# First layer norm shared by ScalarE and VectorE, and a first projection unit taken by halves of the tokens

### What is the reference?

```python
def _layernorm(x, axis=-1, eps=1e-05):
    m = jnp.mean(x, axis=axis, keepdims=True)
    v = jnp.var(x, axis=axis, keepdims=True)
    return (x - m) / jnp.sqrt(v + eps)
...
x = x + _L0_attn_ref(_layernorm(x, axis=-1), ...)   # q, k, v = hidden @ W + b, all heads
x = x + _L0_xattn_ref(_layernorm(x, axis=-1), ctx_4096, ...)
x = x + _L0_ffn_ref(_layernorm(x, axis=-1), ...)
```

### What does the change do?

The statistics of tiles 0 and 1 go on to their variances before those of tile 2 are taken. Tiles 0 and 2 are normalised on ScalarE, as scale times x plus a bias, where VectorE makes the bias (minus mean times the reciprocal root); tiles 1 and 3 stay on VectorE. VectorE copies out the high part of tile 0, ahead of normalising tile 3; ScalarE makes the other three. The first projection unit takes the eight matmuls on high tokens as two halves of 256 tokens, 16 matmuls in all, the first half after the high parts of tiles 0 and 1, the second after those of tiles 2 and 3; the four matmuls on the low tokens come last with 512 tokens each, as before. Transposes of all four tiles stay ahead of the unit in TensorE's order.

```diff
...
@@ -497,10 +501,32 @@
             for n in range(WARM_UP):
                 pe.matmul(p_flat[0][:, 0:P], ident[:], ones[:], start=True, stop=True)
             for t in range(NT):
-                pe.wait_ge(ln_done, t + 1)
+                pe.wait_ge(ln_done if t % 2 else ln_done_act, t // 2 + 1)
                 for c in range(NC):
                     mm = pe.transpose(acc[t][:, c * P:(c + 1) * P], xin[:, t, c * P:(c + 1) * P], ident[:])
                 mm.then_inc(xt_ready, 1)
+
+            def first_unit():
+
+                hi, lo = parts(0)
+                pe.wait_ge(w_hi_done, 1)
+                pe.wait_ge(xt_hi_0, 1)
+                for g in range(2):
+                    pe.wait_ge(xt_hi, 1 + 2 * g)
+                    tk = slice(g * S, (g + 1) * S)
+                    for c in range(NC):
+                        pe.matmul(p_flat[2][:, tk], hi[:, c, :], xnt_hi[:, c, tk], start=(g == 0 and c == 0), stop=False,
+                                  skip_group_check=True)
+                    if g == 0:
+                        pe.wait_ge(w_lo_dve, 1)
+                    for c in range(NC):
+                        pe.matmul(p_flat[2][:, tk], lo[:, c, :], xnt_hi[:, c, tk], start=False, stop=False,
+                                  skip_group_check=True)
+                pe.wait_ge(xt_lo, NT)
+                for c in range(NC):
+                    mm = pe.matmul(p_flat[2], hi[:, c, :], xnt_lo[:, c, :], start=False, stop=(c == NC - 1),
+                                   skip_group_check=True)
+                mm.then_inc(proj_ready, 1)
 
             def project(i, r, before):
 
@@ -513,14 +539,7 @@
                 for c in range(NC):
                     pe.matmul(p_flat[2 + n], hi[:, c, :], xnt_hi[:, c, :], start=(c == 0), stop=False)
                     pe.matmul(p_flat[2 + n], lo[:, c, :], xnt_hi[:, c, :], start=False, stop=False)
-                    if not peeled(u, 0, 1):
-                        mm = pe.matmul(p_flat[2 + n], hi[:, c, :], xnt_lo[:, c, :], start=False,
-                                       stop=(c == NC - 1))
-                if peeled(u, 0, 1):
-                    pe.wait_ge(xt_lo, NT)
-                    for c in range(NC):
-                        mm = pe.matmul(p_flat[2 + n], hi[:, c, :], xnt_lo[:, c, :], start=False,
-                                       stop=(c == NC - 1))
+                    mm = pe.matmul(p_flat[2 + n], hi[:, c, :], xnt_lo[:, c, :], start=False, stop=(c == NC - 1))
                 mm.then_inc(proj_ready, 1)
 
             def sum_squares(sums, dst, n):
@@ -531,8 +550,8 @@
                                    start=True, stop=True)
                 mm.then_inc(ssq_ready, 1)
 
-            pe.wait_ge(xt_hi, NT)
-            for r in range(4):
+            first_unit()
+            for r in range(1, 4):
                 project(0, r, 0)
             with pe.Fori(1, NH // 4 - 1) as i:
                 for r in range(4):
@@ -742,8 +761,16 @@
 
             act.wait_ge(consts_made, 1)
             act.copy(ident_r[:], ident[:])
+
+            def normalise_x(t):
+                act.wait_ge(ln_shift, t // 2 + 1)
+                act.activation(xin[:, t, :], xin[:, t, :], ACT.Identity, scale=rstd[:, t:t + 1],
+                               bias=x_bias[:, t:t + 1]).then_inc(ln_done_act, 1)
+
+            normalise_x(0)
             weights_hi(0, 0, 0, 0)
-            for t in range(NT):
+            normalise_x(2)
+            for t in range(1, NT):
                 act.wait_ge(xt_ready, t + 1)
                 act.copy(xnt_hi[:, :, t * P:(t + 1) * P], acc[t][:].rearrange("p (c n) -> p c n", c=NC)
                          ).then_inc(xt_hi, 1)
@@ -1073,6 +1100,11 @@
                 done(n)
                 dve.tensor_scalar(vare[:, t:t + 1], mv[:, t, 1:2], EPS_LN, None, ALU.add).then_inc(ln_var, 1)
 
+            def x_shift(t):
+                dve.wait_ge(ln_rstd, t + 1)
+                dve.scalar_tensor_tensor(out=x_bias[:, t:t + 1], in0=mv[:, t, 0:1], scalar=-1.0,
+                                         in1=rstd[:, t:t + 1], op0=ALU.mult, op1=ALU.mult).then_inc(ln_shift, 1)
+
             def normalise_x(t):
                 dve.wait_ge(ln_rstd, t + 1)
                 dve.tensor_scalar(xin[:, t, :], xin[:, t, :], mv[:, t, 0:1], rstd[:, t:t + 1],
@@ -1082,18 +1114,20 @@
             st0 = x_stats(0)
             st1 = x_stats(1)
             ag0 = aggregate(0, st0)
+            ag1 = aggregate(1, st1)
+            x_variance(0, ag0)
+            x_variance(1, ag1)
             st2 = x_stats(2)
-            x_variance(0, ag0)
-            ag1 = aggregate(1, st1)
+            x_shift(0)
+            ag2 = aggregate(2, st2)
             st3 = x_stats(3)
-            x_variance(1, ag1)
-            ag2 = aggregate(2, st2)
-            normalise_x(0)
             x_variance(2, ag2)
             ag3 = aggregate(3, st3)
             normalise_x(1)
             x_variance(3, ag3)
-            normalise_x(2)
+            x_shift(2)
+            dve.wait_ge(xt_ready, 1)
+            dve.tensor_copy(xnt_hi[:, :, 0:P], acc[0][:].rearrange("p (c n) -> p c n", c=NC)).then_inc(xt_hi_0, 1)
             normalise_x(3)
 
             def weights_lo(i, r, before):
@@ -1109,7 +1143,7 @@
 
             weights_lo(0, 0, 0)
             for t in range(NT):
-                dve.wait_ge(xt_hi, t + 1)
+                dve.wait_ge(xt_hi if t else xt_hi_0, max(t, 1))
                 tt = slice(t * P, (t + 1) * P)
                 dve.tensor_tensor(xnt_lo[:, :, tt], acc[t][:].rearrange("p (c n) -> p c n", c=NC),
                                   xnt_hi[:, :, tt], ALU.subtract).then_inc(xt_lo, 1)
```

More of the change, by code:

```diff
@@ L166, in decoder_layer @@
         cb = here("cb", [P, NT], F32, small_at + 6016)
+        x_bias = here("x_bias", [P, NT], F32, pt_at)
         rsd = here("rsd", [P, NT], F32, small_at + 5632)
@@ L196, in decoder_layer @@
         ln_done = sem("ln_done")
+        ln_shift = sem("ln_shift")
+        ln_done_act = sem("ln_done_act")
+        xt_hi_0 = sem("xt_hi_0")
         xt_ready = sem("xt_ready")
```

### What did one profiled run look like?

One profiled execution on the slowest core, in us unless ns is written; L12 is line 12 of the kernel. 1 busy time (PEld: TensorE's weight loads), 2 busy tenths in 40 slices (PEclk: granted clock), 3 DMA queues, 4 the chain that ended last, 5 costly groups with the idle time before them and its releaser, 6 DMA issues.

```text
span 535.6 us, 9738 instructions
## 1 busy us (share of the span) xinstructions
PE 521.4 (97%) x3213; PEld 462.6 (86%) x3213; DVE 331.6 (62%) x696; ACT 354.8 (66%) x741; POOL 271.0 (51%) x228
## 2 busy tenths in 40 slices
PE   6999999999999999999999999999999999998997
PEld 5888888888888889999999999999999999986586
DVE  6254444266666667666666666666666666666855
ACT  3566666556666767767767776776777677677730
POOL 3344444364444446564646546464555646455440
PEclk8999999999999999999999999999999999999999
DMA  5444635232333221211222121121132412220002
GB/s 183 124 135 137 233 97 176 80 93 90 95 96 96 78 81 40 59 61 60 59 59 48 50 59 59 59 59 59 46 115 61 137 61 60 60 70 30 1 1 80
DMA packets 23494, 43.42 MB, mean 81 GB/s; under 512 B 3632, under 2 KB 3888, under 8 KB 23216
## 3 DMA queue, kind: packets, MB, share of 16 engines
q1 hardware_dynamic: 23472, 43.13, 26.7%
HBM read 41.03 MB, written 2.10 MB: 81 GB/s over the span
## 4 chain that ended last, share of the span: by engine, by line
PE 92%; DVE 4%; ACT 2%; DMA 1%; issue 0%; POOL 0%; SPq 0%; DVEq 0%
PE p_t L514 5%; PE p_v L593 5%; PE p_v L595 5%; PE p_t L515 5%; PE p_o L517 5%; PE p_o L515 5%; PE p_v L594 5%; PE p_o L514 5%; PE p_t L517 5%; PE acc L612 5%; PE acc L613 5%; PE acc L614 5%; PE p_t L579 5%; PE p_o L631 3%; PE p_o L633 3%; PE p_o L632 3%
## 5 line engine op out<-in xcount | busy, mean ns | idle before, releaser
L1102 DVE TENSOR_TENSOR w_lo<-raw,w_hi 128x512 fp32r<-128x512 f32 x64 | 44.2, 690 | 78.0 <-ACT w_hi L724 78.0
L969 POOL TENSOR_TENSOR wo_lo<-raw,wo_hi 128x512 fp32r<-128x512 f32 x31 | 40.1, 1293 | 100.5 <-ACT wo_hi L858 100.5
L724 ACT CAST w_hi<-raw 128x512 fp32r<-128x512 f32 x64 | 39.9, 623 | 67.6 <-PE p_t L517 30.3
L793 ACT ACTIVATE probs<-p_s,nbias,rq_t 128x256 f32<-128x256 f32 x128 | 71.3, 562 | 19.1 <-DVE nbias L1205 19.1
L593 PE MATMUL p_v<-w_hi,xnt_hi 128*128 128x256 f32 x256 | 77.2, 301 | 0.0
L595 PE MATMUL p_v<-w_hi,xnt_lo 128*128 128x256 f32 x256 | 72.3, 283 | 0.0
L594 PE MATMUL p_v<-w_lo,xnt_hi 128*128 128x256 f32 x256 | 72.2, 282 | 0.0
L951 POOL TENSOR_TENSOR acc_k<-acc_k,square 128x512 f32<-128x512 f32 x32 | 41.7, 1302 | 53.6 <-ACT square L739 53.6
L951 POOL TENSOR_TENSOR acc_q<-acc_q,square 128x512 f32<-128x512 f32 x32 | 43.5, 1360 | 40.2 <-ACT square L739 39.9
L842 ACT CAST pt_hi<-p_t 128x512 fp32r<-128x512 f32 x64 | 37.4, 584 | 38.8 <-PE p_t L579 38.8
L969 POOL TENSOR_TENSOR w_lo<-raw,w_hi 128x512 fp32r<-128x512 f32 x32 | 44.8, 1401 | 20.6 <-ACT w_hi L776 20.6
(11 more groups left out here) (275 smaller groups left out, 1487.0 us busy)
## 6 DMA issues: line engine op xcount, KB each, us to landing
raw<-in_wv SPq DMA_DIRECT2D x36, 256.0 KB, 2.6
raw<-in_wk SPq DMA_DIRECT2D x32, 256.0 KB, 2.6
raw<-in_wq SPq DMA_DIRECT2D x32, 256.0 KB, 2.6
raw<-in_wo SPq DMA_DIRECT2D x31, 256.0 KB, 2.6
ctx_f<-in_ctx SPq DMA_DIRECT2D x4, 512.0 KB, 3.6
xin<-in_x SPq DMA_DIRECT2D x4, 256.0 KB, 3.7
xb<-in_x SPq DMA_DIRECT2D x4, 256.0 KB, 6.1
ctx_kept<-ctx_k SPq DMA_DIRECT2D x1, 1024.0 KB, 5.1
```

The lines of the kernel that those rows point to most:

```text
L793: act.activation(probs[:, b, a, :], p_s[:, a, :], ACT.Exp, bias=nbias[:, b, a:a + 1], scale=rq_t[:, 2 * b + a:2 * b + a + 1], accum_out=rs ...
L969: pool.tensor_tensor(dst, raw[:, slot, :], hi, ALU.subtract).then_inc(w_lo_pool, 1)
L1102: dve.tensor_tensor(w_lo[:, n, 0:NC * DH], raw[:, r, :], w_hi[:, n, 0:NC * DH], ALU.subtract).then_inc(w_lo_dve, 1)
```

### How fast was the old version?

| what | before |
|---|---|
| median of 3 runs (lowest, highest) | 537.58 us (535.88, 537.9) |
| the profiled execution's own time | 537.49 us, span 535.6 us |
| TensorE (PE) busy | 521.4 us, 97% of the span |
| VectorE, ScalarE, GpSimd busy | 62%, 66%, 51% |
| chain that ended last | PE 92%, DVE 4%, ACT 2%, DMA 1% |
| PE busy in the first 13.40 us, mean granted clock there | 8.14 us, 0.87 |
| the same from 13.40 to 20.00 us | 6.60 us, 1.00 |

### Did it help?

New time over old: 0.9973, so close to no change.

The changed kernel takes 535.2 us, the median of 16 executions (534.42 to 537.15). The kernel before, beside it on the same chip, takes 536.33 us in 16 executions (535.7 to 539.68). The ratio is 0.9973 with a 95% interval of 0.9962 to 0.9984: faster by 0.27%, small but told apart from no change. The ratio is not that of the two medians, which are 1.13 us or 0.21% apart.

What follows compares the result with a forecast made beforehand. The prediction took TensorE, 97% busy, to bound the kernel, so an earlier second projection unit should count whole: 0.7 + 0.7 - 0.1 = about 1.3 us (0.25%) gained, giving 536.2 us, range 534.9 to 537.6.

Steps and rivals of the forecast that it cites:

- a shorter start reaches the end whole: Whole kernel: with TensorE 97% busy, the distance the second projection unit moves forward from 15.59 us should reach the end whole.
- the 12 transposes end 0.7 us earlier: TensorE, ahead of the first unit: 12 transposes start at about 8.4 rather than 9.08 and end near 11.2, 0.7 us gained.
- the clock only as a risk of the change: Start: granted clock falls for the earlier, more broken start, first unit's 3 us double, 539.3 us; slower given 0.03.
- the mean of 0.87: The granted clock's average over the first 13.4 us, named in the prediction's strongest way to the other side.
- Another 0.7 us less 0.1: First unit: halves remove the wait for ScalarE's last copy, 0.66 us with latencies; 16 matmuls take 1.9 us against 1.8.
- they end at 13.1 us: VectorE's four low parts, 2.48 us, begin near 10.6 and end near 13.1, when the 16 matmuls end: little or no wait.
- ScalarE's share as what lets the tiles come early: Ahead of the transposes: ScalarE normalises tile 0 at about 7.0 us while VectorE does tile 1, done at about 8.3.
- The spread of 2 us among three runs before: Measured time: the three runs before spread over 2 us, more than the gain; within 0.5% was given 0.9.
- The sum of 1.3 us: Whole kernel: 0.7 + 0.7 - 0.1 = about 1.3 us gained, 0.25%.

### Why was the prediction near in its size and wrong in a term?

The main cause of the measured 0.27% is a shorter chain in the first 14 us: executions at the full clock (a mean granted clock of 0.999 or more) gain 0.8 us (535.28 against 536.10 us). The larger part of it comes from VectorE's order, for with the statistics of tiles 0 and 1 finished ahead of those of tile 2, tile 0 normalised ahead of those of tile 3, and nothing else changed, the kernel took 535.86 us, at the full clock 0.5 to 0.7 us less than the kernel before. GpSimd's reciprocal root, which has 0.86 us of the chain before, is then off the chain. A second, smaller part is that fewer executions of the changed kernel had TensorE's clock fall during the start: 19 of 70 of the kernel before (12 on one chip, 7 on the other), 2 of 28 of the changed one. On the chip where both were sorted by clock, that gives another 0.5 us on average; that the change prevents falls is not shown.

- **That a shorter start reaches the end whole: right.** Span less the start of the second unit is 520.0 us before and 519.9 after, and 519.9 or 520.0 in each of the other six profiles.
- **That the 12 transposes end 0.7 us earlier: about right as a distance, wrong in its times.** The prediction let them run from 8.4 to 11.2 us, at the 2.84 us of the profile before. That length was read from an execution in which the granted clock had fallen to 0.50 at that very place. Without a fall and with the third tile landing at the same 6.04 us, in the kernel before with four more warm-up matmuls, they took 1.94 us and the second unit began at 14.73 us, not 15.59: 0.9 us was the clock. The prediction counted the clock only as a risk of the change, when it was a cost of the kernel before in that execution; it named the mean of 0.87 and did not ask which matmuls it had slowed. The length drops out of the 0.7 us itself: without a fall the transposes end at 10.61 us in the unchanged kernel and at 9.94 in the changed one, 0.67 apart, though the loads landed differently in the two.
- **Another 0.7 us less 0.1, as the first unit no longer waits for the copy of the last tile: the step that failed.** From the end of the transposes to the second unit it is 3.72 us in the unchanged kernel without a fall (10.61 to 14.33) and 3.53 in the changed one (9.94 to 13.47): about 0.2 us gained, not 0.6. The wait for the copy is gone, but 0.42 us of waiting came in behind it, for the four low parts of the tokens, which VectorE makes and the unit's last four matmuls read. I had forecast that they end at 13.1 us, just as the 16 matmuls ahead of those four do, so that they bring no wait or a short one. They do begin earlier, at 9.75 us for 10.6, but TensorE is earlier by more, as its transposes are not slowed (first matmul at 9.70 for 11.2), and VectorE's 2.47 us then outlast the 16 matmuls. With the first unit whole again and all else of the change kept, the ratio to before was 0.9976, against 0.9973 and 0.9977 for the full change: the halves' gain is not told apart from nothing.
- **ScalarE's share as what lets the tiles come early: not borne out.** With the new order and the halves, but all tiles normalised on VectorE, the kernel was 0.16 us slower than the changed one at the full clock (535.44 against 535.28 us), within the spread of either. ScalarE takes 0.81 us to normalise a tile and VectorE 0.52.
- **The spread of 2 us among three runs before, set against the gain as if it were mere noise: wrong.** Over 16 executions of each the gain stands clear of no change. Part of that spread is the clock, which the mean of each execution shows: a median of 536.56 us without a fall, 537.6 to 537.8 at 0.996 and 538.7 to 539.7 at 0.994 on one chip. But the executions without a fall spread over 2 us there as well (535.68 to 537.78).
- **The sum of 1.3 us against about 1.4 measured** (0.27% of 536.33; 1.1 by the medians) agrees by luck: at the full clock 0.8 us is gained, and fewer falls, which the sum did not have, bring it near.

The Trainium skill, "TensorE: Matmul & The Clock Gate", section "What's actually happening", says that one and the same kernel begins with differing numbers of slow matmuls from execution to execution and advises against fitting to one count. The traces agree: the same ten warm-up matmuls took 3.83 us in one execution of the kernel before and 4.64 in another. The granted clock reads 1.00 over the whole warm-up in both, although none of the 20 recorded pieces of those matmuls took under 421 ns in the second, and some took 274 ns in the first. So the record, and with it the mean clock of an execution, does not count a slow beginning.

Two things stay open. About ten of 27 executions of the kernel before lie near 537.5 us on one chip without a fall in the recorded clock; none of them was traced, and a longer slow beginning, which the mean would not show, is one possible cause among others. And why fewer executions of the changed kernel have a fall is not shown. In its two profiles TensorE goes from the warm-up to the transposes without idling, but the unchanged kernel idled 1.63 us in the execution that fell and 0.42 us in one that did not. With 14 warm-up matmuls one execution of 12 fell, but with the new order and the halves three of 12 did, though the profiled execution of that kernel has no such gap.

### What carries over to other kernels?

Before a duration goes into a sum, look at the granted clock of its own window, and sort the executions by mean clock: a start-up stretch read from one profile may be from an execution whose clock fell. The record can read 1.00 over a slow beginning, so compare the durations of equal matmuls too. A slowed stretch misleads twice: it is too long itself, and it hides the wait that a faster one would meet, here that for VectorE's low parts. When several edits shorten a fill, find the engine with the longest unbroken work in it. Here that was VectorE, and putting its own operations in an order that hides GpSimd's latency gave most of the gain; what moving work off it and cutting TensorE's unit in two added was not told apart from nothing.

### What did the runs show of the hardware?

- In one execution TensorE's granted clock fell to 0.50 after 3.83 us of warm-up matmuls, 1.63 us of idling and 0.66 us of transposes, in the gap of 0.33 us ahead of the next transposes; those 12 took 2.84 us, against 1.94 in executions without a fall. On one chip executions with a lower mean clock took about 1.2 us (at 0.996) or 2.6 us (at 0.994) longer, on the other about 1.7 and 3.4 us.
- The granted clock read 1.00 over the warm-up of every profile, while its ten matmuls took 3.83 us in one and 4.64 us in others.
- Loads issued at the same times landed differently: VectorE had the third 256 KB token tile at 5.05 us in one profile, 5.45 in another, 6.04 in two and 6.25 in a further one, differences as large as what most of the edits gained.
